# A decoder layer on eight cores: the first scan input as a product, sums shared out, side products moved behind the scan

**Profiler page.** How to read it: one execution, slowest core, us unless ns; L and a number is a source line. 1 busy time by engine, 2 the same in 40 slices (tenths; PEclk the granted TensorE clock), 3 DMA queues, 4 the chain that set the end, 5 groups by cost and what they waited for, 6 DMA issues and landing times.

```text
span 70.4 us, 1310 instructions; the slowest of 8 cores (68.5 to 70.4 us)
## 1 busy us (share of the span) xinstructions
PE 65.0 (92%) x447; PEld 51.2 (73%) x447; DVE 41.4 (59%) x126; ACT 31.1 (44%) x99; POOL 20.7 (29%) x46
## 2 busy tenths in 40 slices
PE   4999999969979999999999999999999999999940
PEld 1598977848578988855365787489379989999930
DVE  5637779478999999408717364432437326555570
ACT  2590667472994768532350701322125424444400
POOL 5679976980958466100200000002000000000000
PEclk9999999999999999999999999658999999999999
DMA  0949989999997000000000000000000000000001
GB/s 0 170 98 270 169 235 365 236 386 307 287 293 211 15 0 5 0 5 0 0 0 9 0 0 0 0 0 0 0 0 9 0 0 0 0 0 0 0 0 37
DMA packets 3402, 5.47 MB, mean 78 GB/s; under 512 B 314, under 2 KB 1092, under 8 KB 3396
## 3 DMA queue, kind: packets, MB, share of 16 engines
q1 hardware_dynamic: 3252, 5.35, 28.4%
q10 hardware_dynamic: 144, 0.05, 0.3%
HBM read 5.33 MB, written 0.07 MB: 77 GB/s over the span
## 4 chain that ended last, share of the span: by engine, by line
PE 85%; DVE 6%; POOL 3%; issue 2%; ACT 1%; DVEq 0%; POOLq 0%
PE bank L892 11%; PE bank L559 11%; PE bank L884 9%; PE bank L657 8%; PE bank L664 8%; PE bank L787 3%; POOL hs L395 2%; PE bank L804 2%; PE bank L716 2%; DVE acc L1130 2%; PE bank L634 2%; PE bank L580 1%; PE bank L795 1%; PE bank L586 1%; PE bank L595 1%
## 5 line engine op out<-in xcount | busy, mean ns | idle before, releaser
L892 PE MATMUL bank<-x4t,w 128*128 128x128 f32 x64 | 12.4, 280 | 0.0
L559 PE MATMUL bank<-idle 128*128 128x512 bf16 (+2 forms) x32 | 11.1, 433 | 1.0 <-POOL idle L325 1.0
L884 PE MATMUL bank<-w,hid 128*128 128x128 f32 x64 | 11.9, 276 | 0.0
L535 ACT ACTIVATE hid<-bank,cv 128x128 f32<-128x128 f32 x16 | 5.9, 367 | 11.1 <-PE bank L892 11.0
L892 PEld LDWEIGHTS bank<-x4t,w 128*128 128x128 f32 x64 | 9.5, 192 | 0.5 <-DVE x4t L1122 0.4
L1139 DVE TENSOR_SCALAR hid<-bank,cv 128x128 f32<-128x128 f32 x16 | 5.6, 350 | 7.3 <-PE bank L892 7.2
L1032 DVE TENSOR_TENSOR_SCAN hs<-dA,bank 128x512 f32<-128x512 f32 x8 | 9.3, 1205 | 0.4 <-PE bank L657 0.4
L884 PEld LDWEIGHTS bank<-w,hid 128*128 128x128 f32 x64 | 9.5, 192 | 0.0
L454 ACT ACTIVATE dA<-bank,negA 128x126 f32<-128x126 f32 x32 | 8.7, 406 | 1.4 <-DVE bank L1020 1.4
L657 PE MATMUL bank<-diag_bn,du_t 128*128 128x256 f32 x32 | 8.2, 385 | 0.6 <-DVE du_t L1023 0.6
L657 PEld LDWEIGHTS bank<-diag_bn,du_t 128*128 128x128 f32 x32 | 5.8, 190 | 1.5 <-issue 0.8
(11 more groups left out here) (245 smaller groups left out, 112.2 us busy)
## 6 DMA issues: line engine op xcount, KB each, us to landing
w<-in_W_dram SPq DMA_DIRECT2D x1, 2048.0 KB, 12.0
ws<-in_w_self_dram SPq DMA_DIRECT2D x1, 260.0 KB
wm<-in_w_mamba_dram SPq DMA_DIRECT2D x2, 128.0 KB, 3.1
wc<-in_w_cross_dram SPq DMA_DIRECT2D x1, 256.0 KB, 3.4
wm<-in_w_mamba_dram SPq DMA_DIRECT2D x1, 161.0 KB, 4.1
X<-in_x_dram SPq DMA_DIRECT2D x1, 64.0 KB, 1.9
CT<-in_ctx_t_dram SPq DMA_DIRECT2D x1, 64.0 KB, 4.5
out_dram<-acc SPq DMA_DIRECT2D x1, 64.0 KB, 1.6
```

The source lines that it names most:

```text
L535: nc.scalar.activation(hid[:, f % 8, :], p_hid[f % 4][:, 0:T], ACT.Relu, bias=col("b1", f)).then_inc(hid_even, 1)
L559: nc.tensor.matmul(dst[:, 0:n * P], idle[:, :].to_broadcast([P, P]), idle[:, :].to_broadcast([P, n * P]), start=True, stop=True)
L884: nc.tensor.matmul(p_exp[e % 3][:, 0:D], hid[:, f % 8, :], w2[:, f, :], start=(f % FT == 0), stop=(f % FT == FT - 1)).then_inc(exp_ps, 1)
L892: nc.tensor.matmul(p_hid[f % 4][:, 0:T], w1[:, f // FT, (f % FT) * P:(f % FT + 1) * P], x4t[:, :], start=True, stop=True).then_inc(hid_ps, 1)
```

**Timings so far.**

| What | us |
|---|---|
| time before, median of 2 (lowest, highest) | 71.47 (71.23, 71.71) |
| the profiled execution: its own time | 72.13 |
| its span, core 0, granted clock 0.976 | 70.4 |
| spans of the cores 1 to 7 | 68.5 to 69.7 |
| busy, of the span: PE, PEld | 65.0, 51.2 |
| busy: DVE, ACT, POOL | 41.4, 31.1, 20.7 |
| chain of waits: PE, DVE, POOL, issue, ACT | 85%, 6%, 3%, 2%, 1% |

**Task.**

```
# x: (16, 64, 128); each core has 2 sequences = 128 tokens
# 1. Mamba block on layernorm(x)
xp, z = split(ln(x) @ in_proj_w.T)          # 256 channels each
u = silu(causal_conv4(xp) + conv_b)
B, C, dt = split(u @ x_proj_w.T)            # 16, 16, 1 columns
delta = clip(softplus(dt @ dt_proj_w.T + dt_proj_b), 0.001, 0.1)
state[n] = exp(-delta * exp(log_A[n])) * state[n] + delta * B[n] * u   # over t, n = 0..15
y = sum_n C[n] * state[n] + u * D
x = x + (ln(y) * norm_w + norm_b) * silu(z) @ out_proj_w.T
# 2. cross attention to ctx, 16 heads of 8, block mask of 32, biases bq bk bv bo
x = x + softmax(mask((ln(x) @ Wq + bq) @ (ctx @ Wk + bk).T / sqrt(8))) @ (ctx @ Wv + bv) @ Wo + bo
# 3. self attention with one head, then 8 experts of 512 hidden columns
h = ln(x); h = h + attention(h)
gates = softmax(h @ Wg + bg)
x = x + h + sum_e gates[e] * (relu(h @ W1[e] + b1[e]) @ W2[e] + b2[e])
```

**Patch.**

- Loads: the u weights and dt_row are issued by ScalarE, the u weights ahead of the vector columns; the small projection columns (w_x) are loaded apart from and ahead of the output weights; b2 and bg are loaded as copies in all partitions.
- Scan: step 0's input is no longer injected. TensorE broadcasts B of step 0 (p_b0), and VectorE multiplies it with du into the bank. GpSimd adds the two states of odd steps too, so `add_state` adds one half for the steps 0 to 5. ScalarE makes kt and vx ahead of the decays, and GpSimd makes kx.
- Side products: bias, weight and constant-score products move behind `y`, into places where unused matmuls stood; `split`, `x1`, `x1t` and `probs` of those go, `y` comes in.
- Experts: the gate bias is added by VectorE; the bias sum of the experts is made by GpSimd and added to acc by VectorE ahead of expert 5.

```diff
@@ loads
-            sp.dma_start(wm[:, 0:DI], w_mamba[:, 0:DI]).then_inc(w_u_in, 16)
             sp.dma_start(wm[:, DI:SSM_AT], w_mamba[:, DI:SSM_AT]).then_inc(w_z_in, 16)
-            sp.dma_start(dtw[:, :], dt_row).then_inc(dt_in, 16)
-            sp.dma_start(wm[:, SSM_AT:], w_mamba[:, SSM_AT:]).then_inc(w_ssm_in, 16)
+            sp.dma_start(wm[:, SSM_AT:OUT_AT], w_mamba[:, SSM_AT:OUT_AT]).then_inc(w_x_in, 16)
+            sp.dma_start(wm[:, OUT_AT:], w_mamba[:, OUT_AT:]).then_inc(w_out_in, 16)
...
+            act.dma_start(wm[:, 0:DI], w_mamba[:, 0:DI]).then_inc(w_u_in, 16)
             act.dma_start(cv[:, :], cols).then_inc(vec_in, 16)
+            act.dma_start(dtw[:, :], dt_row).then_inc(dt_in, 16)
@@ GpSimd
-            for p in range(0, STEPS, 2):
+            for b in range(B):
+                last = nc.gpsimd.tensor_tensor(kx[:, b], kt[:, b]...to_broadcast([P, HQ, S]), head..., ALU.mult)
+            last.then_inc(kx_ready, 1)
...
+            for p in range(0, STEPS - 2, 2):
                 weigh_even(p)
+                pool.wait_ge(weighted_pool, p // 2 + 1)
+                sum_states(p)
+                pool.wait_ge(weighted_dve, p // 2 + 1)
+                sum_states(p + 1)
+            weigh_even(STEPS - 2)
...
+            pool.wait_ge(gate_ready, 1)
+            for i in range(2):
+                ... tensor_tensor(bterm[:, es, :], b2b[:, es, :], gate[:, es]..., ALU.mult)
+            for i, n in enumerate((4, 2, 1)):
+                ... tensor_tensor(dst, bterm[:, 0:n, :], bterm[:, n:2 * n, :], ALU.add)
@@ ScalarE
-            act.wait_ge(a_negated, 1)
+            act.wait_ge(k_ps, 1)
+            nc.scalar.activation(kt[:, :, :], p_k..., ACT.Identity, bias=col("x_bk")).then_inc(k_ready, 1)
+            act.wait_ge(v_ps, 1)
+            ... vx copies ...
             act.wait_ge(delta, 1)
             decays(0)
...
             copy_c(6)
-            ... kx, vx, xbias, fbias copies ...
+            act.wait_ge(wqc_ps, 1)
             nc.scalar.activation(wqc[:, :], p_wqc, ACT.Copy).then_inc(wqc_ready, 1)
-            ... wvt, wqkt copies ...
             act.wait_ge(y_ready, NH)
@@ TensorE, ahead of the scan
+            pe.wait_ge(z_ready, 1)
+            for k in range(K):
+                for h in range(NH):
+                    last = nc.tensor.matmul(p_b0[:, k * T:(k + 1) * T], w_x[:, h, k:k + 1].to_broadcast([P, P]),
+                                            u[:, h, :], start=(h == 0), stop=(h == NH - 1))
+            last.then_inc(b0_ps, 1)
...
-            keep_warm("split", bank[2])
-            pe.wait_ge(diag_b0_ready, 1)
             pe.wait_ge(du_t_ready, 1)
-            inject(0)
+            pe.wait_ge(dbu0_ready, 1)
             inject(1)
@@ TensorE, behind step 5 of the scan
+            nc.tensor.matmul(p_wqc, cm[:, :], xwq, start=True, stop=True).then_inc(wqc_ps, 1)
+            pe.wait_ge(summed_pool, 6)
+            add_state(5, (0,))
-            ... p_bias, p_fbias, p_wqc, p_wvt, p_wqkt products ...
-            pe.wait_ge(kx_ready, 1)
-            pe.wait_ge(state, STEPS - 1)
-            constant_scores(0)
-            constant_scores(1)
-            bias_scores(0)
-            bias_scores(1)
             pe.wait_ge(weighted_pool, STEPS // 2)
             add_state(STEPS - 2, (0, 1), last_one=True).then_inc(y_ps, 1)
...
             last.then_inc(back_ps, 1)
-            bias_scores(2)
-            bias_scores(3)
-            keep_warm("x1", p_q)
+            for i in range(QUARTERS):
+                constant_scores(i)          # now in partition 32 * i
+            for i in range(QUARTERS):
+                bias_scores(i)
             pe.wait_ge(x1_ready, 1)
             nc.tensor.transpose(p_x2t[:, 0:P], x1[:, :], ident[:, :]).then_inc(x1_t, 1)
-            keep_warm("x1t", p_q)
+            ... p_bias products ...
@@ VectorE
+            nc.vector.tensor_tensor(p_dbu[0]..., du..., p_b0..., ALU.mult).then_inc(dbu0_ready, 1)
             dve.wait_ge(dut_ps, 1)
             nc.vector.tensor_copy(du_t[:, :], p_dut[:, 0:DI]).then_inc(du_t_ready, 1)
@@ experts
-                    nc.tensor.matmul(p_gate[:, 0:E], ones[0:1, :], row_of("bg"), start=False,
-                                     stop=True).then_inc(gate_ps, 1)
-                    nc.tensor.transpose(p_gt[0:E, 0:P], gate[:, :], ident[:, :]).then_inc(gate_t, 1)
-                    nc.tensor.matmul(p_res[:, 0:D], gt[:, :], b2s[:, :], start=False, stop=True).then_inc(res_ps, 1)
...
+                if e == ACC_BIAS:           # 5
+                    dve.wait_ge(bsum_ready, 1)
+                    nc.vector.tensor_tensor(acc[:, :], acc[:, :], bsum[:, :], ALU.add).then_inc(acc_biased, 1)
```

More of the change, by code:

```diff
@@ L91, in decoder_layer @@
         w2 = sb("w2", [P, TILES, D])
-        b2s = sb("b2s", [E, D])
+        b2b = sb("b2b", [P, E, D])
+        bgb = sb("bgb", [P, E])
         ident = sb("ident", [P, P])
@@ L194, in decoder_layer @@
         gate = sb("gate", [P, E])
-        gt = sb("gt", [E, T])
+        gl = sb("gl", [P, E])
+        bterm = sb("bterm", [P, E, D])
+        bsum = sb("bsum", [P, D])
         hid = sb("hid", [P, 8, T])
@@ L230, in decoder_layer @@
[L230 to L233, removed]
+        x_in, vec_in, w_u_in, dt_in, b2_in = semaphores("x_in vec_in w_u_in dt_in b2_in")
+        expert, out_done, pool_step, ident_ready, pick_ready = semaphores(
+            "expert out_done pool_step ident_ready pick_ready")
@@ L244, in decoder_layer @@
         frecip, acc_first, gmaxed, grecip, normed_3 = semaphores("frecip acc_first gmaxed grecip normed_3")
[L245 to L256, removed]
+        heads_ready, x1_t, wqc_ready, q_raw_ready, rsb2_ps = semaphores(
+            "heads_ready x1_t wqc_ready q_raw_ready rsb2_ps")
+        qt_ready, neg_max, shift_ps, x2_t, x2r_ready = semaphores("qt_ready neg_max shift_ps x2_t x2r_ready")
+        wqkt_ps, wqkt_ready, g_raw_ready, rsb3_ps, xs_ready = semaphores(
+            "wqkt_ps wqkt_ready g_raw_ready rsb3_ps xs_ready")
+        g_ps, g_ready, mqk_ps, mqk_ready, bt_ps = semaphores("g_ps g_ready mqk_ps mqk_ready bt_ps")
+        bt_ready, diag_b_ready, dut_ps, du_t_ready, dbu_ps = semaphores(
+            "bt_ready diag_b_ready dut_ps du_t_ready dbu_ps")
+        weighted_dve, summed_pool, gx_ready, self_in, cross_in = semaphores(
+            "weighted_dve summed_pool gx_ready self_in cross_in")
+        experts_in, b0_ps, dbu0_ready, wqc_ps, bg_in = semaphores("experts_in b0_ps dbu0_ready wqc_ps bg_in")
+        glogits, bias_step, bsum_ready, acc_biased, derived = semaphores(
+            "glogits bias_step bsum_ready acc_biased derived")
+        w_x_in, w_out_in = semaphores("w_x_in w_out_in")
         block = ctx.enter_context(nc.Block())
+        FB, CM, NEG_A, HEAD = 1, 2, 3, 4
         def col(name, i=0, n=1):
@@ L313, in _ @@
             sp.dma_start(ws[:, :], w_self).then_inc(self_in, 16)
-            sp.dma_start(b2s[:, :], b2).then_inc(b2_in, 16)
             sp.dma_start(w1[:, :, :], W1.rearrange("e h f -> h e f")).then_inc(experts_in, 16)
             sp.dma_start(w2[:, :, :], W2.rearrange("e (t p) h -> p (e t) h", p=P)).then_inc(experts_in, 16)
+            sp.dma_start(bgb[:, :], row[:, ROW["bg"][0]:].rearrange("o n -> (o n)").partition_broadcast(P)).then_inc(
+                bg_in, 16)
+            sp.dma_start(b2b[:, :, :].rearrange("p e d -> p (e d)"),
+                         b2.rearrange("e d -> (e d)").partition_broadcast(P)).then_inc(b2_in, 16)
             sp.wait_ge(expert, E)
@@ L396, in weigh_even, with sum_states @@
                                         ALU.mult).then_inc(weighted_pool, 1)
[L397 to L400, removed]
-            for p in range(0, STEPS, 2):
-                weigh_even(p)
+            pool.wait_ge(derived, HEAD)
+            pool.wait_ge(k_ready, 1)
+            for b in range(B):
+                last = nc.gpsimd.tensor_tensor(kx[:, b], kt[:, b].unsqueeze(1).to_broadcast([P, HQ, S]),
+                                               head[:, :].unsqueeze(2).to_broadcast([P, HQ, S]), ALU.mult)
+            last.then_inc(kx_ready, 1)
+            def sum_states(p):
+                nc.gpsimd.tensor_tensor(hs[:, p, :, 0], hs[:, p, :, 0], hs[:, p, :, 1],
+                                        ALU.add).then_inc(summed_pool, 1)
+            for p in range(0, STEPS - 2, 2):
+                weigh_even(p)
+                pool.wait_ge(weighted_pool, p // 2 + 1)
[3 more added lines that the diff above has]
+            weigh_even(STEPS - 2)
             pool.wait_ge(x1_ready, 1)
@@ L409, in _ @@
             nc.gpsimd.tensor_tensor(x23[:, :], x2[:, :], xn3[:, :], ALU.add).then_inc(x23_ready, 1)
+            pool.wait_ge(b2_in, 16)
+            pool.wait_ge(gate_ready, 1)
+            for i in range(2):
+                es = slice(i * E // 2, (i + 1) * E // 2)
+                nc.gpsimd.tensor_tensor(bterm[:, es, :], b2b[:, es, :],
```

(132 more changed lines are left out.)

116 lines of the change are left out of this document (49 added, 67 removed).

**Estimate beforehand.** TensorE's program order was taken to bound the kernel where the change acts. The terms gave 71.47 - 4.3 + 0.5 - 0.65 = 67.0 us; the forecast said 67.2, 65.8 to 69.2 in eight of ten.

**Effect.** Run time went down by 5.4%.

| | before | after |
|---|---|---|
| time, median (lowest, highest), us | 71.53 (70.74, 72.66) | 68.59 (67.38, 70.59) |
| ratio, 95% interval | 1 | 0.946 (0.941, 0.951) |
| profiled execution: own time; span of the slowest core | 72.13; 70.4 | 67.44; 65.5 |

A forecast was written before the change was run, and what follows sets the result against it.

The forecast's parts named there:

- TensorE's program order: End of scan: VectorE's 3.00 us wait behind side products goes; y begins near 27.6 instead of 31.95, 4.3 us saved in all.
- The start of the scan: First scan begins near 14.8 instead of 16.14, 1.4 us earlier, counted among the 4.3 us saved up to y.
- the delay of the decays: Ahead of the first scan: ScalarE's new kt and vx copies should delay the decays by about 0.3 us.
- the product of du and the broadcast B: Scan step 0: takes transpose, copy and inject off the path; the scan begins about 1.1 + 0.1 us after the decays begin.
- The pace of the scan: First scan to end of y_last: VectorE keeps its 12.8 us; GpSimd, with three more sums, about keeps up.
- Given back behind y: Some moved side products stand in front of x1's transpose, the query product and the maxima: 0.5 us put back.
- The experts: Two products, gate transpose and restart save 1.0 us together; the bias addition on VectorE gives 0.35 back: 0.65 saved.
- The new loads change nothing: Start of the kernel: no effect from the new loads, since the start is bound by the computation.
- the strongest way to end on the other side: Lower TensorE clock over a long stretch, GpSimd behind in the scan: about 72.0 us; a part likelier than none.

**Why the prediction was right in size, and where it missed.**

**The main cause, as predicted: TensorE's program order.** The forecast was that VectorE, done with the scan, stood 3.0 us idle because TensorE first worked through bias, weight and score products that nobody needed yet, and that moving them would end that wait. The wait is 0.3 us now, and the stretch from the first scan to y took 2.7 us less (15.80 to 13.10). With this move alone in the old kernel, scan to y fell from 15.80 to 13.48 us and the time to 0.969 of before; with it alone undone in the new kernel, scan to y rose from 13.10 to 15.02 and the time to 0.966. Up to y the move is worth 2.3 us when made first and 1.9 when made last; behind y 0.2 us of it is lost again.

**The start of the scan, forecast 1.4 us earlier: 0.87.** It began at 15.03 instead of 15.90 in the mean of the cores. The forecast had two terms, and the one that was too small is the delay of the decays. From the decays to the first scan 1.7 us were to go, and 1.7 went (2.84 to 1.17). The decays were to come 0.3 us later and came 0.8 later (13.06 to 13.86): u itself 0.27, and the way from u to the decays 0.53 (4.60 to 5.13).

**What took the 1.7 us away: the product in part.** The forecast gave all of it to the product of du and the broadcast B, which takes transpose, copy and inject off the path. With step 0 injected again, and TensorE fed with unused matmuls so that its clock held, decays to scan took 1.88 us: 0.7 is the product's. The other 1.0 came with TensorE's order, as TensorE used to reach the transposes of du 1.1 us after du was ready and now follows after 0.15. The product also spares VectorE the first two diagonals ahead of the decays, so that without it u to scan took 7.52 us, 1.2 more than with it. The forecast missed a condition, too. The same product in the old kernel, without the other moves, brought nothing (7.85 us from u to scan, before 7.44), and there VectorE still made kt and waited 1.25 us for a later k product. That the move of kt to ScalarE is what the product needed is read from this trace; no run has these two changes alone. And the products with the broadcast B have a second use: without them and without a filler TensorE idled for 2.2 us ahead of the transposes of du, its granted clock fell to 0.50 in seven of eight cores, and in one of them the first two injects took 2.95 us instead of 1.99.

**The delay of the decays, forecast 0.3 us by ScalarE's new copies: too small, and the wrong cause.** ScalarE had finished the copies 0.66 us before the decays in four cores and 0.17 before in the other four. The decays waited for VectorE, where the split of B and C now stands ahead of du and delta. In the first four cores two instructions of the split, a cast and a subtraction, took 0.69 and 0.60 us; in the other four the cast took 0.22, and there u to scan is 6.05 us instead of 6.54. The Trainium skill, "SBUF — State Buffer", section "SBUF: two separate sides", says that GpSimd and some forms of VectorE instructions share a pair of ports, and that the one that starts first holds it for its whole instruction while the other is blocked. The trace agrees for this cast: where it took 0.69, GpSimd's instruction beside it ran its usual 0.61 and the cast ended 0.08 us behind it; where it took 0.22, it had begun up to 0.05 us ahead of GpSimd's instruction, which then took 0.64 to 0.69. The short cast of core 2, whose GpSimd instruction began at 11.94:

```profile
11.90 0.22 DVE L1029 CAST bc<-rem 32x128 bf16<-32x128 f32 x1
```

**The pace of the scan, forecast unchanged with GpSimd about keeping up: right.** From the first scan to the end of y_last it took 12.8 us before and after, and TensorE started the last addition 0.05 us after GpSimd's last weighing. GpSimd did more than keep up: with three more sums its last weighing ended 11.8 us after the first scan instead of 12.2. Before, it waited 1.23 us there for ScalarE's copy of C, now 0.26 for the scan itself. These 0.4 us are also what separates the whole change (scan to y 13.10 us) from the side products moved with all else old (13.48). What the extra sums on GpSimd bring alone wasn't tried.

**Given back behind y, forecast 0.5 us: too much.** From y to the experts the median core took 18.26 us before and 18.44 after, 0.2 us more; with the side products put back it was 18.26 again, so the 0.2 is theirs. The places of the unused matmuls held nearly all of the moved work; the four constant and four bias scores ended before x1 was ready.

**The experts, forecast 0.65 us saved: 0.8.** TensorE's part got 1.1 us shorter (forecast 1.0): from the first hidden product to the last hidden tile 14.96 us became 13.84. VectorE's last row of additions got 0.3 us longer (1.25 to 1.57) for the bias addition. No run undoes this part alone.

**"The new loads change nothing": wrong for the start, with no effect on the time that could be measured.** The u weights now go first in ScalarE's queue. The vector columns land behind them, GpSimd waits 0.15 to 1.65 us for them in all eight cores, and ScalarE's table load begins at 2.3 us instead of 1.23. u came 0.27 us later in the mean. With the loads put back the wait was gone, but the time of the slowest core stayed at 0.947 of before. The start of a core also depends on how soon its matmuls come to full speed, and with the loads put back u came over 2 us later in two cores than in the earliest.

**The sum.** 4.45 us were forecast and 3.9 measured, while the span fell by 4.35 us in the mean of the cores (69.23 to 64.88). Up to y 4.3 us were forecast and 3.6 came: 0.87 at the start of the scan and 2.7 behind it. Less given back behind y and more saved in the experts made up for most of that in the span. That the sum came so close is therefore in part luck. What the forecast named as the strongest way to end on the other side, a lower granted clock over a long stretch with GpSimd falling behind in the scan, did not come: the mean granted clock of the cores was 0.974 to 1.000, before 0.975 to 1.000.

**What to carry to other kernels.**

Look for the work that stands in an engine's queue ahead of what the path waits for, and move it into places that hold filler; here that move alone was worth 3%. Before taking a producer off the path, look at what the same engine's queue still waits for: the product for the first scan step was worth 1.2 us to the start of the scan in the changed kernel and nothing in the old one, where VectorE stood waiting ahead of it. A change that swaps one path for another also has to be set against the old path in the new order: 1.0 of the 1.7 us between the decays and the scan stayed without the product. And work taken from TensorE can cost its clock, so the idle time that it leaves has to be compared with what was there.

**What the runs showed of the hardware.**

- In the changed kernel with step 0 injected again, TensorE was idle for 2.1 to 2.2 us ahead of the transposes of du in all eight cores, and in seven of them the granted clock then fell to 0.50 (1.2 GHz); in the eighth it stayed at 1.00, so the length of the gap alone doesn't decide. With four unused matmuls ahead of the gap it was idle for 1.34 to 1.39 us there and kept 1.00 in all eight (0.5 to 1.0 us in the changed kernel).
- In the first 10 us the same eight convolution matmuls took 1.05 us in most cores and 1.72 to 1.92 in four cores of three profiles, while the record of the granted clock showed 1.00 in both. In the slow cores they started 0.21 us apart, in the others 0.11. The matmuls' durations have to be read there. The Trainium skill, "TensorE: Matmul & The Clock Gate", section "What's actually happening", says that TensorE starts at the half rate and that the point of the rise varies. The durations agree with it.
- Two constant-score matmuls that read the same partition took 0.39 us together in the kernel before. Two that read different groups of partitions took 0.28 in the changed kernel with the side products put back, and four of them 0.29 in the changed one.
- A VectorE cast from fp32 to bf16 of 32x128 took 0.22 us in four cores, where it began up to 0.05 us ahead of GpSimd's next instruction, which then ran longer. It took 0.69 in the other four, where the two began together and GpSimd's ran its usual length; this moved the first scan by 0.5 us.
